# Indirect transfers of a token block spread over both layers of a mixture-of-experts stage

**Profile.** One profiled execution on the slowest core, in us unless ns is written; L12 is line 12 of the kernel. 1 busy time (PEld: TensorE's weight loads), 2 busy tenths in 40 slices (PEclk: granted clock), 3 DMA queues, 4 the chain that ended last, 5 costly groups with the idle time before them and its releaser, 6 DMA issues.

```text
span 1414.4 us, 22080 instructions; the slowest of 8 cores (1393.1 to 1414.4 us)
## 1 busy us (share of the span) xinstructions
PE 1045.9 (74%) x7804; PEld 701.9 (50%) x7804; DVE 492.3 (35%) x1140; ACT 482.6 (34%) x940; POOL 372.4 (26%) x352
## 2 busy tenths in 40 slices
PE   1415645567676776876099989898989989898995
PEld 0303423344454444544075656566575656566572
DVE  5675466856874676444301010110101010110100
ACT  2203533266445544562040413223140413223140
POOL 3101222203321221220234232324233232323200
PEclk9966777779868977997599999999999999999998
DMA  5605465436764001107471996599321998101000
GB/s 123 120 1 104 47 89 86 72 67 90 108 96 66 31 31 36 55 31 205 162 243 44 226 209 145 124 187 215 99 48 37 201 201 162 47 1 46 1 3 0
DMA packets 49656, 136.59 MB, mean 97 GB/s; under 512 B 23008, under 2 KB 23952, under 8 KB 41360
## 3 DMA queue, kind: packets, MB, share of 16 engines
q0 software_dynamic: 39472, 94.28, 37.1%
q1 hardware_dynamic: 10080, 40.91, 9.1%
HBM read 427.80 MB, written 36.72 MB: 328 GB/s over the span
## 4 chain that ended last, share of the span: by engine, by line
PE 58%; DVE 17%; ACT 8%; issue 7%; DVEq 3%; DMA 3%; another core or an unknown queue 2%; ACTq 1%; POOL 0%; SPq 0%; POOLq 0%
PE pq L841 23%; PE pq L857 21%; PE pq L743 5%; DVE arena L1139 3%; DVE arena L1137 3%; DMA x2d<-arena 2%; ACT arena L1517 2%; DVE arena L993 1%; ACT arena L1521 1%; DVE arena L1106 1%; DVE arena L1114 1%; DVE arena L1165 1%; ACT arena L1493 1%; PE pq L810 1%
## 5 line engine op out<-in xcount | busy, mean ns | idle before, releaser
L841 PE MATMUL pq<-arena 128*128 128x256 bf16 x2816 | 335.2, 284 | 45.4 <-issue 22.6
L841 PEld LDWEIGHTS pq<-arena 128*128 128x128 bf16 x2816 | 284.6, 102 | 96.6 <-issue 51.1
L1443 ACT ACTIVATE arena<-pq,arena 128x256 bf16<-128x256 f32 x352 | 165.6, 474 | 462.1 <-PE pq L841 413.1
L857 PE MATMUL pq<-arena 128*128 128x512 bf16 x1408 | 309.0, 379 | 0.0
L857 PEld LDWEIGHTS pq<-arena 128*128 128x128 bf16 x1408 | 136.9, 98 | 159.0
L1344 DVE COPY arena<-pq 128x1024 bf16<-128x1024 bf16 x22 | 15.2, 692 | 522.9 <-PE pq L870 522.9
L432 POOL DMA_INDIRECT arena<-we2t,widx_u x80 | 79.1, 989 | 206.1 <-PE pq L857 206.1
L424 POOL DMA_INDIRECT arena<-we1t,widx_u x80 | 79.7, 996 | 196.1 <-PE pq L841 170.2
L458 POOL TENSOR_TENSOR arena<-arena 128x1024 bf16<-128x1024 bf16 x16 | 31.4, 1962 | 291.2 <-PE pq L676 275.2
L743 PE MATMUL pq<-arena 128*128 128x512 bf16 x256 | 79.0, 464 | 0.1
L983 DVE TENSOR_TENSOR arena<-pq,arena 128x512 f32<-128x512 f32 x44 | 27.3, 683 | 127.1 <-PE pq L857 127.1
(11 more groups left out here) (208 smaller groups left out, 1370.5 us busy)
## 6 DMA issues: line engine op xcount, KB each, us to landing
arena<-x SPq DMA_DIRECT2D x29, 512.0 KB, 4.0
x2d<-arena SPq DMA_DIRECT2D x16, 513.0 KB, 7.5
w1b<-we1t POOLq DMA_DIRECT2D x16, 512.0 KB, 14.7
w2b<-we2t POOLq DMA_DIRECT2D x16, 512.0 KB, 15.0
arena<-w1b SPq DMA_DIRECT2D x8, 1024.0 KB, 18.8
arena<-w2b SPq DMA_DIRECT2D x8, 1024.0 KB, 8.2
arena<-wwT POOLq DMA_DIRECT2D x1, 2048.0 KB, 21.6
arena<-woT POOLq DMA_DIRECT2D x1, 2048.0 KB, 18.0
```

Source lines behind the costliest of these rows:

```text
L841: mm = nc.tensor.matmul(pk[i % 3][:, 0:256], k.w1(c)[:, kc, fi * 128:(fi + 1) * 128], k.xhT(b % 2)[:, kc, :], start=(kc == 0), stop=(kc == ...
L857: mm = nc.tensor.matmul(pk[4 + u * 2 + jh][:, 0:512], k.h1(c * 4 + fs)[:, u * 128:(u + 1) * 128], k.w2(c)[:, fs, jh * 512:(jh + 1) * 512], ...
L1443: s.activation(k.h1(f), k.pk[(b * 32 + f) % 3][:, 0:256], AF.Relu, bias=k.be1g(b % 2)[:, f:f + 1]).then_inc(k.sem.s_relu, 1)
```

**Starting point.**

| what | value |
|---|---|
| time, median of 3 runs | 1421.05 us (1420.39 to 1445.03) |
| the profiled execution's own time | 1416.31 us |
| its span (slowest core, core 5); all cores | 1414.4 us; 1393.1 to 1414.4 us |
| busy: PE, DVE, ACT, POOL | 74%, 35%, 34%, 26% |
| chain that ended last: PE, of it layer 1 (L841), layer 2 (L857) | 58%, 23%, 21% |
| PE idle before layer-1 matmuls (L841) | 45.4 us |
| granted TensorE clock, core 5, 1106 to 1160 us | 1.00 |
| the same, 1100 to 1106 us and 1226 to 1232 us | 0.60 and 0.57 |
| DMA share, 1120 to 1160 us (a change of expert) | 1.03 to 1.04 at 208 to 213 GB/s |
| DMA share, 1200 to 1250 us (no change) | 0.12 |

**Reference program.**

```python
x = x + _L0_attn_ref(_layernorm(x), ...)
# feed-forward on xn = _layernorm(x):
logits = jnp.einsum('blh,he->ble', xn, Wr) + br
top_expert = jnp.argmax(logits, axis=-1)
mask = jax.nn.one_hot(top_expert, 4)
for e in range(4):
    h1 = jax.nn.relu(jnp.einsum('blh,hf->blf', xn, We1[e]) + be1[e])
    oe = jnp.einsum('blf,fh->blh', h1, We2[e]) + be2[e]
    out = out + mask[..., e:e + 1] * oe
x = x + out
```

**Patch.** Before, at the start of block b GpSimd issues in a row: two row gathers, both bias gathers for block b + 1, the first weight chunk, and the two output scatters of block b - 1. After, the row gathers stand ahead of weight chunks 2 and 4 of layer 1, each behind a wait for half of that chunk's groups; in layer 2 the scatters follow weight chunks 0 and 1, the second bias chunk 2, and the first bias chunk 3. What is transferred is the same.

```diff
-    gather_tokens(nc, eng, k, dr, 0, last_token, last_bias)
+    for u in range(2):
+        gather_rows(nc, eng, k, dr, 0, u, last_token)
+    gather_bias1(nc, eng, k, dr, 0, last_bias)
+    gather_bias2(nc, eng, k, dr, 0, last_bias)
     for b in range(NB):
-        if b + 1 < NB:
-            if b >= 2:
-
-                eng.wait_ge(d_y(k, (b + 1) % 3), 32 * ((b - 2) // 3 + 1))
-            eng.wait_ge(k.sem.s_be2, b + 1)
-            if b >= 1:
-                eng.wait_ge(k.sem.s_relu, 32 * b)
-            gather_tokens(nc, eng, k, dr, b + 1, last_token, last_bias)
         for c in range(8):
             if b + 1 < NB:
+                if c in (2, 4):
+                    eng.wait_ge(k.sem.s_h1, 32 * b + 4 * c + 2)
+                    if b >= 2:
+                        eng.wait_ge(d_y(k, (b + 1) % 3), 32 * ((b - 2) // 3 + 1))
+                    gather_rows(nc, eng, k, dr, b + 1, c // 2 - 1, last_token)
                 eng.wait_ge(k.sem.s_h1, 32 * b + 4 * c + 4)
                 nc.gpsimd.indirect_dma_start(out=k.w1f(c), ...)
-            if c == 0 and b > 0:
-                eng.wait_ge(k.sem.s_y, 4 * b)
-                scatter_tokens(nc, eng, k, out_d, b - 1, last_token)
         for c in range(8):
+            eng.wait_ge(k.sem.s_g2f, 8 * b + c + 1)
             if b + 1 < NB:
-                eng.wait_ge(k.sem.s_g2f, 8 * b + c + 1)
                 nc.gpsimd.indirect_dma_start(out=k.w2f(c), ...)
+            if c < 2 and b > 0:
+                eng.wait_ge(k.sem.s_y, 4 * b)
+                scatter_rows(nc, eng, k, out_d, b - 1, c, last_token)
+            if c == 2 and b + 1 < NB:
+                eng.wait_ge(k.sem.s_be2, b + 1)
+                gather_bias2(nc, eng, k, dr, b + 1, last_bias)
+            if c == 3 and b + 1 < NB:
+                if b >= 1:
+                    eng.wait_ge(k.sem.s_relu, 32 * b)
+                gather_bias1(nc, eng, k, dr, b + 1, last_bias)
```

More of the change, by code:

```diff
@@ L425, in prog_gpsimd @@
                                              bounds_check=last_weight, oob_is_err=False).then_inc(d_w1(k, c), 16)
-            if c == 0 and b > 0:
-                eng.wait_ge(k.sem.s_y, 4 * b)
-                scatter_tokens(nc, eng, k, out_d, b - 1, last_token)
         for c in range(8):
+            eng.wait_ge(k.sem.s_g2f, 8 * b + c + 1)
             if b + 1 < NB:
-                eng.wait_ge(k.sem.s_g2f, 8 * b + c + 1)
                 nc.gpsimd.indirect_dma_start(out=k.w2f(c), out_offset=None, in_=dr["we2t"][:], in_offset=rows_at(k.widx_u[:, b + 1, c:c + 1]),
                                              bounds_check=last_weight, oob_is_err=False).then_inc(d_w2(k, c), 16)
+            if c < 2 and b > 0:
[8 more added lines that the diff above has]
+                gather_bias1(nc, eng, k, dr, b + 1, last_bias)
     eng.wait_ge(k.sem.s_y, 4 * NB)
-    scatter_tokens(nc, eng, k, out_d, NB - 1, last_token)
+    for u in range(2):
+        scatter_rows(nc, eng, k, out_d, NB - 1, u, last_token)
     for slot in range(3):
@@ L465, in pool_kdw, with gather_rows, gather_bias1, gather_bias2 @@
     nc.gpsimd.tensor_tensor(hv(k.kdw[n % 2]), hv(k.xn[n % 12]), sc_kind(k, 0, n), ALU.mult).then_inc(k.sem.s_kdw, 1)
[L468 to L472, removed]
+def gather_rows(nc, eng, k, dr, b, u, last_token):
+    nc.gpsimd.indirect_dma_start(out=k.x2g(b % 3, u), out_offset=None, in_=dr["x2d"][:],
+                                 in_offset=rows_at(k.slot_u[:, 2 * b + u:2 * b + u + 1]),
+                                 bounds_check=last_token, oob_is_err=False).then_inc(d_xg(k, b % 3), 16)
+def gather_bias1(nc, eng, k, dr, b, last_bias):
     nc.gpsimd.indirect_dma_start(out=k.be1g(b % 2), out_offset=None, in_=dr["be1t"][:], in_offset=rows_at(k.bidx_u[:, b:b + 1]),
                                  bounds_check=last_bias, oob_is_err=False).then_inc(d_be1(k, b % 2), 16)
+def gather_bias2(nc, eng, k, dr, b, last_bias):
     nc.gpsimd.indirect_dma_start(out=k.be2g, out_offset=None, in_=dr["be2t"][:], in_offset=rows_at(k.bidx_u[:, b:b + 1]),
                                  bounds_check=last_bias, oob_is_err=False).then_inc(k.sem.d_be2, 16)
[L479 to L483, removed]
+def scatter_rows(nc, eng, k, out_d, b, u, last_token):
+    nc.gpsimd.indirect_dma_start(out=out_d[:], out_offset=rows_at(k.slot_u[:, 2 * b + u:2 * b + u + 1]),
+                                 in_=k.x2g(b % 3, u, 0, 1024), in_offset=None,
+                                 bounds_check=last_token, oob_is_err=False).then_inc(d_y(k, b % 3), 16)
 def prog_tensor(nc, eng, k):
```

**Outcome.** The edit cost 2.4% of the run time.

The changed kernel is slower: its executions took 1452.56 to 1455.24 us (1453.78 us the profiled one) against 1416.31 to 1421.05 us before, a ratio of 1.0242 with a 95% interval of [1.0221, 1.0263]. Executions in which half of the cores ran at a lower granted clock than the rest are left out of this and every other comparison of times (the medians with them are 1481.76 and 1420.72 us). The forecast was 1429 us, in a range of 1396 to 1452 us.

The account below looks back on a forecast made before the run. The prediction took TensorE to set the pace over eleven token blocks. Removed pauses (-77 us) plus late first-bias waits and lower clock at three expert changes (+85 us) gave +8 us: 1429 us, range 1396 to 1452 us.

Parts of the forecast that it names:

- a pause of TensorE: Start of the nine blocks before the last: during seven indirect issues ScalarE's ReLUs stop and TensorE idles 1.28 and 3.40 us.
- a queue that serves in order: GpSimd's transfers at a change of expert: served in issue order, about 18.9 MB in 102.3 us, 185 GB/s.
- a wait of 22 to 27 us: First ReLU after each of three expert changes: first bias lands at 81 to 86 us, TensorE dry at 58 to 59.
- the sum: Whole kernel: -77 us from removed pauses plus 85 us from late first bias gives +8 us.
- The gain: Nine blocks at 63.9 us against a last block of 55.6 us: about 75 us removed, some 2 us more in block 0.
- The cost: Three expert changes: waiting for the first bias plus 4 us of lower clock behind it, 3 x 28 = 85 us.
- Step 1 that failed: Block starts: spreading seven issues into at most pairs removes 8.3 us in each of nine blocks, about 75 us.
- Step 2 that failed: Three expert changes: first bias behind 15.2 MB, 77 to 82 us, costs 85 us; token rows and weights still in time.
- the token rows: Gathered rows for the next block, now issued behind weight chunks: claimed to still arrive in time.
- The rival of the prediction: First bias at expert changes: not held behind weight chunks, only gain left, about 1350 us; faster by over 2% had chance 0.16.
- half the wait: First bias at expert changes: held only half as long as forecast, time 1400 us; no separate chance given.

**Why the prediction was wrong.**

**The main cause of the measured outcome.** The 128 short rows of the first bias for the next block are issued in the middle of layer 2 instead of at the block's start. When the next block has another expert, they stand in GpSimd's one transfer queue behind 12 weight chunks of 1.05 MB. Core 2's timeline shows issue at 1008.65, use at 1061.23, and TensorE idle for 37.9 us between; its three such waits (24.7, 37.9 and 37.2 us) sum to 99.8 us. With that one gather put back and all else as changed, the kernel took 1410.98 us (ratio 0.9881 to the kernel before); with that one gather moved and all else as before, core 2's span rose by 39 us; behind 16 chunks instead of 12, the three waits grew by 19 us each on average and the time to 1536.99 us.

**What held.** The prediction read two mechanisms from the trace: a pause of TensorE when GpSimd issues seven transfers in a row, and a queue that serves in order. Both are there. It forecast for the first bias a landing 81 to 86 us after its block starts and a wait of 22 to 27 us on each change of expert; on core 5, whose trace it had read, the waits were 19.9, 20.5 and 22.9 us, and the pauses are gone. That core's span went from 1414.4 to 1416.1 us where the sum said +8. That this is so near is in part luck, as both terms were too large. The gain was sized at 9 x 8.3 = 75 us against a last block of 55.6 us, but a block without the pause takes 56.5 us, so that the nine blocks could gain 66 us. The cost was sized at 85 us, and the nine blocks of core 5 lost 70 us to the waits and the slower matmuls behind them. The Trainium skill, "DMA: Bandwidth & Descriptors", section "Two DMAs through the same engine are not ordered", says that within one queue of one engine descriptors start in order though they may complete otherwise; the runs agree as far as the start goes, since the waits grew by 19 us on average with four chunks more ahead.

**Step 1 that failed: the gain of 75 us was taken from one core and credited to all.** Seven issues in a row paused TensorE only on cores 4 to 7. Cores 0 to 3 ran blocks of about 56.5 us in the kernel before wherever the expert stayed the same, against 62.7 to 64.8 us on core 5. The metric is the slowest core, and cores 2 and 3 ended only 10.5 and 7.5 us before core 5 and had no pause to lose. While core 5 stands still, they decide. A look at the block lengths of one core of the other half would have shown it.

**Step 2 that failed: the size of the wait on those cores, and what it replaces.** The sum had about 28 us for each of three changes of expert, 85 us, from core 5's queue at 185 to 197 GB/s. On core 2 the 15.2 MB ahead of the bias took 78.9 us at the first change (193 GB/s) and TensorE waited 24.7 us, much as on core 5. At the other two they took 92.1 and 91.4 us (165 GB/s) and TensorE waited 37.9 and 37.2 us: core 3 replaced its weights in the same time, which the prediction hadn't looked at. That makes 99.8 us of waits in all. Against it stood not the pause but something that the prediction said was in time: the token rows. On core 2 they already held TensorE for 50.6 us in the kernel before, behind the same backlog; now TensorE waits earlier, for the bias, and no longer for them. So core 2's sum is -50.6 + 99.8 = +49 us, measured +48.2; less the 10.5 us by which it was ahead of core 5 makes +38 us in the profiled spans. The predicted +8 us was near for the core it was read from and wrong for the core that sets the time; the measured time of 1453.78 us lies just above the range of 1396 to 1452 us.

**The rival of the prediction**, that the short gather isn't held behind the chunks, with 1350 us, or 1400 us with half the wait, fell: no core shows it. (By the prediction's own terms half the wait would give 1421 - 77 + 43 = 1387 us.) Its price was off, too. With the first bias put back, and so without that wait, the kernel took 1410.98 us, as core 2 then waited for token rows and second bias; even core 5 came only to 1378.2 us, 36 us less than before instead of 75, because without pauses it waits 26.0 us for token rows.

**What to carry to other kernels.**

In these runs GpSimd's DMA queue served in order, so that a small transfer cost what stood ahead of it. Sort issues by when their data are needed and not by when the engine has time, and before moving one back, add up the bytes that will be ahead of it in the worst phase (here a change of weights) and not in the usual one. When the metric is the slowest of several cores, read the same stretch on a core of each half before a gain is credited: a gain on the slowest core alone is worth at most its distance to the next. Look also at what the neighbouring core transfers in the same stretch. Waits behind one backlog replaced each other here: with the first removed, the next grew longer.

**What the hardware showed that was not expected.**

- A row of indirect issues on GpSimd stopped other engines, not only GpSimd. With seven in a row, 1.3 us apart, TensorE idled 4.68 us in a block of core 5; with five, 3.66 us in a block of core 7; with at most pairs, as in the changed kernel, waits other than those for the bias sum to 0.2 us on core 5 and to nothing on cores 4, 6 and 7. On core 5 the profile gives 45.0 us of ScalarE's waits to "remote", so that no instruction that it knows ended them. The cause wasn't found.
- The pause belongs to half of the cores, and not to the same half in all runs. Cores 4 to 7 had it in the kernel before and, shorter, with the scatters or the first bias alone moved. On the chip of the run with both biases put back, the kernel before ran 1424 to 1438 us on cores 0 to 3 and 1386 to 1395 us on cores 4 to 7, and with both biases put back blocks without a change of expert took 56.8 to 57.9 us on cores 0 to 3 and 56.5 us on cores 4 to 7. That it is the same pause on that chip is argued from these numbers; its trace of the kernel before wasn't read.
- The queue drained more slowly while the neighbouring core replaced its weights too. In the changed kernel the 15.2 MB ahead of the first bias took 85.3 to 92.1 us (165 to 178 GB/s) where cores 0 and 1, or 2 and 3, began within 11 us of each other. At the other changes the same four cores took 71.2 to 78.9 us (193 to 213 GB/s), about as cores 4 to 7 (71.0 to 80.0 us), which never began so close together. With the bias behind all 16 chunks it was 112.8 to 114.0 us together and 94.6 to 95.8 us apart. No run moved one core's changes against its neighbour's, so this is read from the times and not shown by an experiment.
